# One-pass bias product in the filter stage of a graph network, in place of a VectorE addition

## The edit

The four biases are also loaded on three partitions (`braw`), split in `setup` into three bf16 parts whose sum is exact, and kept as `b3s`. In `filter_edges` a product of `ones3` (3 x 128, bf16) and the parts of bf2 (3 x 512, the 256 columns read twice) opens the psF bank, the eight fp32 records accumulate onto it, and VectorE's addition and its semaphore go.

```diff
+        b3s, ones3 = sb("b3s", [3, 4, D], BF16), sb("ones3", [3, P], BF16)
+        B0, B1, B2, BF2 = range(4)
...
+                def split_biases(e, link):
+                    for j in range(3):
+                        link(e.tensor_scalar(which[j][:], pcol[0:3, :], float(j), None, ALU.is_equal))
+                    link(e.memset(ones3[:], 1.0))
+                    link(e.tensor_copy(bhigh[:], braw))
+                    link(e.tensor_tensor(brest, braw, bhigh[:], ALU.subtract))
+                    link(e.tensor_copy(bmid[:], brest))
+                    link(e.tensor_tensor(brest, brest, bmid[:], ALU.subtract))
+                    link(e.tensor_scalar(bsum, bhigh[:], which[0][:], None, ALU.mult))
+                    link(e.scalar_tensor_tensor(bsum, bmid[:], which[1][:], bsum, ALU.mult, ALU.add))
+                    link(e.scalar_tensor_tensor(bsum, brest, which[2][:], bsum, ALU.mult, ALU.add))
+                    link(e.tensor_copy(b3s[:], bsum))
...
+                loads += [(braw[:, j, :], b.to_broadcast([3, D])) for j, b in enumerate((b0, bias1, bias2, bf2))]
...
                         e.sem_inc(freed, 1)
+                        split_biases(e, link)
...
                         def filt(i, s):
                             hold(e, *done(active, i, s))
                             hold(e, *done(message, i, s, 2))
+                            e.matmul(psF[s % 2][:].rearrange("p (g d) -> p g d", g=G), ones3[:], b3s[:, BF2:BF2 + 1, :].to_broadcast([3, G, D]),
+                                     start=True, stop=False)
                             for k in range(G):
                                 for m in range(K):
                                     mm = e.matmul(psF[s % 2][:, k * D:(k + 1) * D], hid[s][:, m, k * P:(k + 1) * P], wf2s[:, m, :],
-                                                  start=m == 0, stop=m == K - 1)
+                                                  start=False, stop=k == G - 1 and m == K - 1)
...
                             filt = psF[s % 2][:].rearrange("p (g d) -> p g d", g=G)
-                            e.tensor_tensor(filt, filt, bf2s[:].rearrange("p (g d) -> p g d", g=1).to_broadcast([P, G, D]), ALU.add).then_inc(msteps, 1)
-                            e.wait_ge(msteps, i * NS + (s + 1))
                             e.tensor_tensor(fl[s][:], filt, rows[s][:], ALU.mult).then_inc(signal(message, s), 1)
```

More of the change, by code:

```diff
@@ L253, in setup @@
                 firsts, lasts = tmp("firsts", [P, C]), tmp("lasts", [P, C])
+                braw, brest, bsum = [t[0:3].rearrange("p v w -> p (v w)")[:, 0:4 * D].rearrange("p (b d) -> p b d", b=4) for t in (codes, other, moved)]
+                def split_biases(e, link):
[10 more added lines that the diff above has]
+                    link(e.tensor_copy(b3s[:], bsum))
                 below = tmp("below", [P, 2])
@@ L265, in setup @@
                                                   early("weTs", [P, K, attr64T.shape[0]]))
+                bhigh, bmid = early("bhigh", [3, 4, D], BF16), early("bmid", [3, 4, D], BF16)
+                which = [early(f"which{j}", [3, 1]) for j in range(3)]
                 hot, hotc = early("hot", [P, 4, P]), early("hotc", [P, 4, C])
@@ L1744, in filter_edges @@
                 columned, hidden, sourced, active, filtered, compared, message, joined, copied = stages
-                steps, msteps = [semaphore(n) for n in ("steps", "msteps")]
+                steps = semaphore("steps")
                 with nc.Block() as block:
```

## The computation

```python
filt = silu(rbf @ Wf1 + bf1) @ Wf2 + bf2     # rbf: 50000 x 20, Wf1: 20 x 256, Wf2: 256 x 256
msg = x[col] * filt
agg = segment_sum(msg, row)
h = silu(agg @ Wu1 + bu1) @ Wu2 + bu2
out = layernorm(x + x + batchnorm(h))
```

## Where the time went without the edit

| | before |
|---|---|
| median of 3 executions | 7252.73 us (7249.49 to 7252.81) |
| the profiled execution | 7253.61 us, span 7251.9 us |
| psF products, first and last start | 5126.4 and 5909.8 us |
| 5300 to 5500 us: TensorE busy, granted clock | 200.00 us, 1.00 |
| 5300 to 5500 us: VectorE busy | 190.93 us |
| 5300 to 5500 us: ScalarE, GpSimd busy | 109.85 us, 160.13 us |
| first start of the multiplication into fl (L1882), mean | 5130.8 us, 692 ns |

### Its profile

The page is one execution under the profiler, slowest core; times in us unless marked ns, Lnnn a source line. Parts: engine busy times, 40 slices in busy tenths (PEclk is TensorE's granted clock), DMA queues, the critical chain, the costliest instruction groups (busy, mean ns, idle before and its releaser), DMA issues. The chain is left out here.

```text
span 7251.9 us, 84361 instructions
## 1 busy us (share of the span) xinstructions
PE 4180.5 (58%) x18180; PEld 3151.8 (43%) x18180; DVE 6104.8 (84%) x18309; ACT 3582.9 (49%) x9626; POOL 3629.4 (50%) x3562
## 2 busy tenths in 40 slices
PE   7920006999983333338884332000799989999544
PEld 4510005777762222225553332000577768888322
DVE  7996757999988999989998888999899976666676
ACT  4515675777762333327773001344555544444788
POOL 6916776777763333335555663000577750000577
PEclk9965558999995555559996555555899999999655
DMA  9949898999975666659997666777788877877899
GB/s 308 406 165 226 301 312 268 311 306 305 310 267 192 222 222 218 221 190 344 342 341 229 218 218 195 252 251 252 145 137 137 138 153 256 259 257 255 272 316 306
DMA packets 1059889, 1816.89 MB, mean 251 GB/s; under 512 B 228972, under 2 KB 487764, under 8 KB 1059258
## 3 DMA queue, kind: packets, MB, share of 16 engines
q1 hardware_dynamic: 622778, 1070.71, 44.4%
q0 software_dynamic: 188864, 422.78, 23.8%
q10 hardware_dynamic: 247744, 318.00, 12.1%
HBM read 969.77 MB, written 892.60 MB: 257 GB/s over the span
## 5 line engine op out<-in xcount | busy, mean ns | idle before, releaser
L1502 POOL DMA_INDIRECT rows<-T,index_i x784 | 763.1, 973 | 780.4 <-DVE sums L1646 594.1
L2022 POOL DMA_INDIRECT xt<-X,node_i x392 | 370.8, 946 | 950.9 <-POOLq L2092 827.4
L899 ACT ACTIVATE xo<-z,shift,rsd 128x256 f32<-128x256 f32 x1568 | 844.3, 586 | 0.7 <-issue 0.2
L1519 PE MATMUL psE<-encs,attr 4*128 4x256 f32 x784 | 370.0, 649 | 630.3 <-DMA attr<-in_attr3T 629.1
L1770 POOL DMA_INDIRECT A<-comb,ai x392 | 619.8, 1581 | 180.3 <-ACT comb L1831 118.8
L883 ACT ACTIVATE sd<-mean_var,epsc 128x2 f32<-128x2 f32 x784 | 231.4, 295 | 840.5 <-DVE mean_var L878 837.7
L1785 PE MATMUL psH<-rbf,wf1s 20*128 20x256 f32 x784 | 222.8, 403 | 645.4 <-DMA rbf<-in_rbfT 645.4
L1519 PEld LDWEIGHTS psE<-encs,attr 4*128 4x128 f32 x784 | 243.6, 325 | 756.8 <-DMA attr<-in_attr3T 700.9
L871 DVE BATCH_NORM_STATS2 row_stats<-z 128x6 f32<-128x256 f32 x1568 | 564.6, 402 | 0.1
L1257 POOL DMA_INDIRECT xt<-X,turn_i x392 | 370.4, 945 | 252.7 <-DVE xb L1272 185.5
L1422 PE MATMUL psV<-w2s,xT 128*128 128x272 f32 x1568 | 407.8, 403 | 113.8 <-ACT tt L1358 113.8
(11 more groups left out here) (409 smaller groups left out, 13850.7 us busy)
## 6 DMA issues: line engine op xcount, KB each, us to landing
X<-xo ACTq DMA_DIRECT2D x588, 256.0 KB, 3.9
S<-sums SPq DMA_DIRECT2D x196, 544.0 KB, 2.8
st<-S SPq DMA_DIRECT2D x392, 272.0 KB
A<-wide_zero SPq DMA_DIRECT2D x196, 512.0 KB
S<-sums SPq DMA_DIRECT2D x392, 256.0 KB, 4.0
T<-tt ACTq DMA_DIRECT2D x196, 280.0 KB, 4.0
rowsd<-T SPq DMA_DIRECT2D x98, 560.0 KB
T<-tt ACTq DMA_DIRECT2D x196, 272.0 KB
```

Source lines behind the costliest of these rows:

```text
L899: ins = e.activation(y[s][:, k, :], z[s][:, k, :], ACT.Identity, bias=shift[s][:, k, :], scale=rsd[s][:, k, :])
L1502: e.indirect_dma_start(rows[s][:, k, :], None, table, bass.IndirectOffsetOnAxis(ap=at_i[:, c:c + 1], axis=0))\
L1519: mm = e.matmul(psE[s % 2][:, k * EW:(k + 1) * EW], attr[s][:, k, :], weights[:], start=True, stop=True)
```

## Timing with the edit

The kernel now needs 1.5% more time.

The kernel after takes 7365.27 us (median of 4 executions, 7357.1 to 7368.78), the kernel before 7251.11 us beside it (4 executions, 7249.01 to 7252.81). The ratio is 1.0154 with a 95% interval of 1.0141 to 1.0166: the change costs 114 us. The profiled execution of after took 7362.47 us, its span is 7360.8 us, which is 108.9 us more than the span of before.

What follows compares the result with a forecast made beforehand. The prediction took TensorE and VectorE to bound the filter stage almost equally, with TensorE pacing at 4.01 us per step; 7252.7 + 47 (new product) + 9 (setup chain) + 1 (loads) = 7310 us, range 7285 to 7328 us.

Steps and rivals of the forecast that it cites:

- the new setup work: Setup: linked VectorE instructions splitting the biases add about 9 us, counted in full, and four small loads about 1 us.
- TensorE's own floor: Filter stage: TensorE itself needs the 4.01 us between psM groups; VectorE's nearly equal length is chance.
- the removed addition: Filter stage, VectorE: 689 ns less per step, from 4.0 to 3.3 us, gaining nothing if TensorE paces.
- the new product: Filter stage, TensorE: adds 0.21 to 0.30 us per step, 0.24 likely; times 196 steps, 47 us (41 to 59).
- a cheap switch of type: Filter stage, TensorE: changing type for the new product has no large cost, judged from a one-pass bf16 product in setup.
- The prediction's rival: Filter stage: 4.01 us hides VectorE back-pressure; TensorE's floor 3.7 us, new step 3.93 us, kernel 7247 us; no own chance.

## Review

### Why the prediction was wrong

The main cause of the 114 us: TensorE alone paces the filter stage, at 4.01 us per step, and the 3-row bias product put between 128-row products costs 0.51 us per step there, of which 0.30 us is TensorE changing from 128 rows to 3 and back. With the same product on 128 rows (the rest filled with zeros) the step was 4.22 us and the kernel took 7307.3 us in place of 7365.3 us; with the 3-row product moved directly behind the stage's 20-row products the step was 4.22 us and the kernel took 7311.3 us (one execution). With the 3-row product in fp32, so that no type changes, the cost of the row change was still there in the steps at full clock: 5.26 us, where the columns alone would give 4.87 us. The 114 us are made up so: columns 0.21 us times 196 steps, 41 us; row changes 0.30 us times 196, 59 us; what is left, 14 us, fits the new setup work, which alone measured 16 us (8 to 24).

- The prediction took 4.01 us for TensorE's own floor, VectorE's nearly equal length for chance, and the removed addition for worth nothing. Right. With the addition taken away alone the kernel took 7253.7 us beside 7254.3 us, the step stayed 4.01 us, and VectorE only waited more.
- The prediction priced the new product at its columns plus a small weight load and a cheap switch of type, 0.24 us likely and 0.30 us at most, 47 us in all. This is the step that failed. The columns were right (0.21 us measured in both kernels without extra row changes), and the change of type costs nothing that shows. What was missing is a cost of the place: the product has 3 rows, its neighbours on both sides have 128. Entering it took 0.09 us more than the same hand-over took before, leaving it 0.10 us more than its columns, and the eight psF records that follow another 0.10 us, since their first weight load was not drawn forward. The term measured 0.51 us, 100 us in all, twice the 47 us.
- The row that the prediction rested on for this price, the bf16 product in setup, was read rightly, but it could not show the missing part: that product has 128 rows, as its fp32 neighbours have. From its start to the next product is 0.17 us there, the time of its 392 columns at the rate of 512 in 0.216 us:

```profile
149.97 0.33 PE L497 MATMUL psNum<-maskc,mask 128*128 128x392 bf16 x1
150.14 0.82 PE L494 MATMUL psDeg<-hotc,hot 128*128 128x392 f32 x2
```

- The prediction put 10 us on the new setup work, in full. Of the right order: 8.8 us of chain in the trace, a stage that starts 6.3 us later, and 16 us (8 to 24) in times.
- The prediction's rival was that hidden pressure from VectorE made the gaps between psM and psH and between psH and psI. It was wrong, since those gaps, with 0.33 us of idle loading before each, stayed in full when the addition was taken away. But the prediction had no other account of them, and that is the same omission. They stand where the rows change around the 20-row psH product. The kernel before thus already showed the price: psM to psH took 0.95 us for 0.86 us of columns, and psH to psI 1.06 us for another 0.86 us, together 0.29 us for one excursion from 128 rows to few and back. Had these gaps been read as the price of a few-row product, the forecast would have been 0.216 + 0.29 = 0.51 us per step, and 7252.7 + 99 + 10 = 7362 us.

The Trainium skill, page "TensorEngine Tiling (Array Packing)", section "Key Properties", says: "Mode switching requires drain: Changing tiling mode (not just tile) drains the TensorE". The traces fit it as far as they go: the next weight load isn't drawn forward where the row count changes between few and 128, at 0.30 us per change and return, and it is drawn forward from 20 rows to 3 rows. Whether few-row products run in a smaller tiling mode here is not shown: the traces have the row counts and the idle times, not the mode.

### What to carry to other kernels

Before moving work between engines, find which one paces by its start-to-start distance, and test it by deleting the work: a busy share of 95% on VectorE was worth 0 us here. Price a small product on TensorE by its columns and by its neighbours: a product with few rows between 128-row products paid 0.30 us on top of 0.21 us of columns, and it paid nothing on top when it was padded to 128 rows or put directly behind another few-row product. The runs compare only 3, 20 and 128 rows; what happens in between was not tried. The sign of the cost, even when TensorE shows 100% busy, is a weight load that starts together with its own product. Its idle time with the releaser "issue" is no proof alone: in setup of the kernel before, the psDeg load shows 0.23 us of it, yet it starts 0.17 us before its product and costs nothing.

```profile
149.97 0.35 PEld L494 LDWEIGHTS psDeg<-hotc,hot 128*128 128x128 f32 x2 [0.23 <-issue]
```

### What was unexpected of the hardware

With the 3-row product in fp32 the granted clock fell. Over 5400 to 5500 us its mean was 0.82; in one step looked at closely it was 1.00 over the 1.05 us of the 3-row product and 0.57 over the eight psF records behind it, which took 3.18 us in place of the 1.83 us behind the bf16 product. TensorE was busy without a break before and during the fall, and the same work kept the clock at 1.00 from 5446.82 to 5473.10 us. With the bf16 product of the same 3 rows, which takes 0.31 us to the next group, the clock was 1.00 from 5160 us to the end of the stage. So a TensorE that is busy all the time was no guarantee of the full clock here; what made it fall was not tried.
